# Half-size projection steps, an early copy of the turned maxima, and the causal mask added on VectorE

## The edit

The matmuls that added the mask go, with their operands; VectorE in attention a now does what it did in attention b, one fused add and maximum per head, with a row of mask values. Projections of q and k are made in two halves of 256 columns, those of v and the output in four, one at each even tick; the transposes stand at odd ticks. ScalarE copies the turned maxima out of `misc` into `m_turn` first and splits them from there, and TensorE then waits for that copy alone. Values go to a buffer `next_values` and are placed by GpSimd in two copies. In attention b the normalised input has a buffer of its own instead of sharing `x_res`. The store of a batch's result moves later in the DMA queue's order. In the net `z_round` is moved ahead of `h_add`. A DRAM tensor `bias_parts` is declared and not used by the code shown.

```diff
-COS_LAG, ROPE_LAG, ADD_LAG = 3, 4, 5
+COS_LAG, ROPE_LAG, ADD_LAG = 2, 4, 5
 HIGH_LAG = {True: 6, False: 1}
 LOW_LAG = {True: 7, False: 2}
 SCALE_TICK = {True: (7, 15), False: (9,)}
-LATE_TICK = 3
+FIRST_TICK, LATE_TICK = 19, 3
 RES_TICK = {True: (21, 23, 25, 27), False: (19, 20, 21, 22)}
-
-
-JOBS = ((1, "turn_max", (0, 1), 0),
+LHALF = L // 2
+
+
+JOBS = ((0, "item", (1, 1), 1),
+        (1, "turn_max", (0, 1), 0),
+        (2, "item", (2, 0), 1),
         (3, "turn_o", (1, 1), -1),
-        (4, "turn_heads", 0, -1),
-        (5, "turn_heads", 1, -1),
-        (7, "out", 0, -1),
+        (4, "item", (2, 1), 1),
+        (5, "turn_heads", 0, -1),
+        (6, "item", (3, 0), 1),
+        (8, "item", (3, 1), 1),
         (9, "turn_max", (1, 0), 0),
+        (10, "value", 0, 1),
         (11, "turn_o", (0, 0), 0),
-        (12, "item", 2, 1),
-        (14, "out", 1, -1),
-        (16, "item", 3, 1),
-        (18, "turn_max", (1, 1), 0),
+        (12, "value", 1, 1),
+        (13, "turn_heads", 1, -1),
+        (14, "value", 2, 1),
+        (16, "value", 3, 1),
+        (17, "turn_max", (1, 1), 0),
+        (18, "out", 0, -1),
         (19, "turn_o", (0, 1), 0),
-        (20, "value", 0, 1),
-        (21, "value", 1, 1),
-        (22, "turn_z", 0, 2),
+        (20, "out", 1, -1),
+        (21, "turn_z", 0, 2),
+        (22, "out", 2, -1),
         (23, "turn_z", 1, 2),
+        (24, "out", 3, -1),
         (25, "turn_max", (0, 0), 1),
-        (26, "item", 0, 2),
+        (26, "item", (0, 0), 2),
         (27, "turn_o", (1, 0), 0),
-        (30, "item", 1, 2))
+        (28, "item", (0, 1), 2),
+        (30, "item", (1, 0), 2))
...
-        z, res = (sb("z", [P, NT, D]), sb("res", [P, NT, D])) if rotary else (x_res, x_in)
+        z, res = sb("z", [P, NT, D]), sb("res", [P, NT, D]) if rotary else x_in
...
+                pool.affine_select(out=mask_row[:, :], in_=mask_row[:, :], compare_op=ALU.is_ge, fill=FAR,
+                                   base=L - P, pattern=[[-1, L]], channel_multiplier=1).then_inc(set_up, 1)
...
+            def place_first_values(p):
+
+                since(pool, pv_done, at(p, 16, -8))
+                pool.wait_ge(v_ready, at(p, NT, NT))
+                pool.sem_inc(pool_gate, 1)
+                pool.tensor_copy(values[:, :, 0:HT, 0:DH], next_values[:, :, 0:HT, :]).then_inc(first_ready, 1)
+
             def place_late_values(p):
 
+                pool.wait_ge(first_ready, p + 1)
                 since(pool, pv_done, at(p, 16, 0))
-                pool.wait_ge(v_ready, at(p, 2, 2))
                 pool.sem_inc(pool_gate, 1)
-                pool.tensor_copy(values[:, :, HT:H, 0:DH], late_values[:, :, :, :]).then_inc(late_ready, 1)
+                pool.tensor_copy(values[:, :, HT:H, 0:DH], next_values[:, :, HT:H, :]).then_inc(late_ready, 1)
...
-                    if rotary:
-                        since(dve, zt_done, at(p, DT, 0))
-                    else:
-                        since(dve, x_stored, at(p, 16, -32))
...
             def value_bias(p, k):
 
-                src = misc[:, :].rearrange("p (t h d) -> p t h d", t=2, h=H)
-                bv = bv_row[:, :].rearrange("p (h d) -> p h d", h=H)
                 if k == 0:
-                    since(dve, pv_done, at(p, 16, -8))
                     since(dve, late_ready, p)
-                dve.wait_ge(v_proj, at(p, 2, k + 1))
-                dve.tensor_tensor(values[:, 2 * k:2 * k + 2, 0:HT, 0:DH], src[:, :, 0:HT, :],
-                                  bv[:, 0:HT, :].unsqueeze(1).to_broadcast([P, 2, HT, DH]), ALU.add)
-                dve.tensor_tensor(late_values[:, 2 * k:2 * k + 2, :, :], src[:, :, HT:H, :],
-                                  bv[:, HT:H, :].unsqueeze(1).to_broadcast([P, 2, HT, DH]), ALU.add)\
-                    .then_inc(v_ready, 1)
+                dve.wait_ge(v_proj, at(p, NT, k + 1))
+                dve.tensor_tensor(next_values[:, k, :, :].rearrange("p h d -> p (h d)"), misc[:, 0:LHALF], bv_row[:, :],
+                                  ALU.add).then_inc(v_ready, 1)
 
             def score_max(b, s):
 
@@ -642,23 +648,18 @@
                 if not rotary and isinstance(p, int) and p == 0 and s % 8 == 0:
                     dve.wait_ge(table_loaded[2 * t + g], 16)
                 dve.wait_ge(s_done, n + 1)
-                if rotary:
-                    dve.tensor_reduce(out=top[:, g, :].rearrange("p (f c) -> p f c", f=2)[:, :, col],
-                                      in_=s_ps[:, :, 0:keys_of(qt)], op=ALU.max, axis=AX.X)\
-                        .then_inc(max_done, 1)
-                else:
-                    dve.sem_inc(gate, 1)
-                    for f in range(2):
-                        ins = dve.tensor_tensor_reduce(
-                            out=s_ps[:, f, :], in0=s_ps[:, f, :],
-                            in1=table[:, HT * t + 2 * hp + f, P * qt:P * qt + L], scale=1.0, scalar=-3.0e38,
-                            op0=ALU.add, op1=ALU.max, accum_out=top[:, g, HT * f + col:HT * f + col + 1])
-                    ins.then_inc(max_done, 1)
+                dve.sem_inc(gate, 1)
+                keys = keys_of(qt)
+                for f in range(2):
+                    added = mask_row[:, L - keys:L] if rotary else table[:, HT * t + 2 * hp + f, P * qt:P * qt + L]
+                    ins = dve.tensor_tensor_reduce(
+                        out=s_ps[:, f, 0:keys], in0=s_ps[:, f, 0:keys], in1=added, scale=1.0, scalar=-3.0e38,
+                        op0=ALU.add, op1=ALU.max, accum_out=top[:, g, HT * f + col:HT * f + col + 1])
+                ins.then_inc(max_done, 1)
...
             def max_low(p, t, g):
                 dve.wait_ge(m_high, at(p, 4, 2 * t + g + 1))
-                dve.scalar_tensor_tensor(out=m_parts[:, 1, :], in0=misc[0:2 * HT, 0:P], scalar=-1.0,
-                                         in1=m_parts[:, 0, :].bitcast(FP32), op0=ALU.mult, op1=ALU.subtract)\
+                dve.tensor_tensor(m_parts[:, 1, :], m_turn[:, :], m_parts[:, 0, :].bitcast(FP32), ALU.subtract)\
                     .then_inc(m_low, 1)
...
             def add_out(p, k):
                 if k == 0:
                     dve.wait_ge(res_loaded, at(p, 16, 16))
-                dve.wait_ge(out_proj, at(p, 2, k + 1))
-                dve.tensor_tensor(x_res[:, 2 * k:2 * k + 2, :], misc[:, :].rearrange("p (t d) -> p t d", t=2),
-                                  x_res[:, 2 * k:2 * k + 2, :], ALU.add).then_inc(out_added, 1)
+                dve.wait_ge(out_proj, at(p, NT, k + 1))
+                dve.tensor_tensor(x_res[:, k, :], misc[:, 0:LHALF], x_res[:, k, :], ALU.add).then_inc(out_added, 1)
...
-            def add_bias(p, i):
+            def add_bias(p, i, h):
 
                 kind, t = "qk"[i % 2], i // 2
-                act.wait_ge(proj_done, at(p, NI, i + 1))
-                if rotary:
+                act.wait_ge(proj_done, at(p, 2 * NI, 2 * i + h + 1))
+                if h == 0 and rotary:
                     since(act, cos_done, at(p, NI, i))
                     since(act, item_swapped, at(p, 32 * NI, 32 * i))
-                else:
+                if h == 0 and not rotary:
                     since(act, low_done, at(p, NI, i))
-                out, scale = (plain if rotary else qk)[:, :], 1.0
+                out, scale = (plain if rotary else qk)[:, LHALF * h:LHALF * (h + 1)], 1.0
                 if kind == "q" and not rotary:
-                    out, scale = out[:, ::-1], SCALE
-                act.activation(out, misc[:, :], ACT.Identity, bias=vec["b" + kind][:, t:t + 1], scale=scale)\
+                    out, scale = qk[:, LHALF * (1 - h):LHALF * (2 - h)][:, ::-1], SCALE
+                act.activation(out, misc[:, 0:LHALF], ACT.Identity, bias=vec["b" + kind][:, t:t + 1], scale=scale)\
                     .then_inc(item_copied, 1)
...
             def max_high(p, t, g):
+                n = at(p, 4, 2 * t + g)
+                since(act, m_low, n)
+                act.wait_ge(m_turned, at(p, 4, 2 * t + g + 1))
+                act.activation(m_turn[:, :], misc[0:2 * HT, 0:P], ACT.Copy, scale=-1.0).then_inc(m_copied, 1)
+                act.wait_ge(m_copied, at(p, 4, 2 * t + g + 1))
                 since(act, m_loaded[t if g else 1 - t][1 - g], at(p, 64, 64 if t or g else 0))
-                act.wait_ge(m_turned, at(p, 4, 2 * t + g + 1))
-                act.activation(m_parts[:, 0, :], misc[0:2 * HT, 0:P], ACT.Copy, scale=-1.0).then_inc(m_high, 1)
+                act.activation(m_parts[:, 0, :], m_turn[:, :], ACT.Copy).then_inc(m_high, 1)
...
-            def project(p, i):
+            def project(p, i, h):
 
                 kind, t = "qk"[i % 2], i // 2
                 pe.wait_ge(zt_copied, at(p, DT, DT))
                 for j in range(DT):
-                    ins = pe.matmul(misc[:, :], weight[kind][:, j, t * P:(t + 1) * P], zt[:, j, :],
+                    ins = pe.matmul(misc[:, 0:LHALF], weight[kind][:, j, t * P:(t + 1) * P],
```

(92 more changed lines are left out.)

37 lines of the change are left out of this document (11 added, 26 removed).

## What the kernel has to compute

```python
# attention a, on layernorm(layernorm(x) ...) with gamma and beta
q, k, v = heads(xn @ Wq + bq), heads(xn @ Wk + bk), heads(xn @ Wv + bv)
q, k = apply_rope(q), apply_rope(k)
scores = jnp.einsum('bhid,bhjd->bhij', q, k) / jnp.sqrt(jnp.float32(D_HEAD))
mask = jnp.tril(jnp.ones((L, L), jnp.float32))[None, None]
scores = scores * mask + (1.0 - mask) * -1000000000.0
probs = jax.nn.softmax(scores, axis=-1)
x + (einsum('bhij,bhjd->bhid', probs, v) merged) @ Wo + bo
...
# attention b
scores = jnp.einsum('bhqd,bhkd->bhqk', q, k) * scale + attn_mask[None]   # attn_mask = pos_bias[:, i - j + L - 1]
attn = jax.nn.softmax(scores, axis=-1)
```

## Where the time went without the edit

| | us |
|---|---|
| median of 3 runs (lowest to highest) | 3928.29 (3906.46 to 3947.19) |
| the profiled execution's own time | 3913.23 |
| its span in the profile | 3911.5 |
| TensorE matmul busy | 3321.3 (85%) |
| TensorE weight load busy | 1774.6 (45%) |
| VectorE busy | 2585.4 (66%) |
| ScalarE busy | 2054.3 (53%) |
| GpSimd busy | 979.5 (25%) |

### One profiled run, no edit

The page is one execution under the profiler, slowest core; times in us unless marked ns, Lnnn a source line. Parts: engine busy times, 40 slices in busy tenths (PEclk is TensorE's granted clock), DMA queues, the critical chain, the costliest instruction groups (busy, mean ns, idle before and its releaser), DMA issues. The chain is left out here.

```text
span 3911.5 us, 59522 instructions
## 1 busy us (share of the span) xinstructions
PE 3321.3 (85%) x16554; PEld 1774.6 (45%) x16554; DVE 2585.4 (66%) x5778; ACT 2054.3 (53%) x2985; POOL 979.5 (25%) x1116
## 2 busy tenths in 40 slices
PE   3889898888888899998588888888888877799999
PEld 1344444444443576676233333333333333566766
DVE  5456555555553899997366656566666663799997
ACT  2344444444443333332288878888888887233333
POOL 3345444445441222222110110011101100122222
PEclk9789888899897899999688989798899996899999
DMA  3454544544541111111533333333333330111111
GB/s 111 114 139 128 148 124 124 148 124 131 143 112 55 37 47 46 43 48 50 171 100 91 100 87 105 98 87 105 107 91 100 93 100 25 41 47 42 48 46 40
DMA packets 257677, 351.13 MB, mean 90 GB/s; under 512 B 25808, under 2 KB 148560, under 8 KB 257616
## 3 DMA queue, kind: packets, MB, share of 16 engines
q1 hardware_dynamic: 247376, 333.61, 30.3%
q10 hardware_dynamic: 10240, 16.79, 1.7%
HBM read 180.43 MB, written 150.99 MB: 85 GB/s over the span
## 5 line engine op out<-in xcount | busy, mean ns | idle before, releaser
L652 DVE CUSTOM_DVE_ANT_0 b_s_ps<-b_s_ps,b_table 128x512 f32<-128x512 f32 x1024 | 690.2, 716 | 401.2 <-PE b_s_ps L913 383.7
L646 DVE TENSOR_REDUCE a_top<-a_s_ps 128x2 f32<-128x256 f32 (+3 forms) x512 | 422.5, 825 | 341.7 <-PE a_s_ps L922 338.8
L784 ACT ACTIVATE a_probs<-a_st_ps 128x1024 f32<-128x1024 f32 (+3 forms) x512 | 348.2, 700 | 479.2 <-PE a_st_ps L943 457.3
L784 ACT ACTIVATE b_probs<-b_st_ps 128x1024 f32<-128x1024 f32 x512 | 519.7, 1015 | 152.0 <-PE b_st_ps L943 150.4
L773 ACT ACTIVATE b_st_ps<-b_table 128x1024 f32<-128x1024 f32 x512 | 526.3, 1028 | 14.3
L913 PE MATMUL b_s_ps<-b_k_stack,b_q_stack 48*128 48x512 f32 x1024 | 258.9, 502 | 221.4 <-DVE b_top L652 207.9
L1375 PE MATMUL f_down<-wd_t,f_h_t 128*128 128x256 f32 x1536 | 356.3, 382 | 5.9 <-DVE f_x_out L1249 4.2
L1352 PE MATMUL f_gate<-wgu_t,f_z_t 128*128 128x352 f32 x1024 | 350.5, 465 | 3.0 <-ACT f_z_t L1295 3.0
L1145 POOL TENSOR_TENSOR f_h_dq<-f_h_q,f_h_scale 128x704 f32<-128x704 f32 x128 | 177.7, 1388 | 688.4 <-DVE f_h_q L1223 688.4
L1356 PE MATMUL f_up<-wgu_t,f_z_t 128*128 128x352 f32 x1024 | 348.5, 463 | 0.0
L960 PE MATMUL b_o_ps<-b_probs,b_values 128*32 128x512 f32 x2048 | 333.6, 730 | 0.0
(11 more groups left out here) (170 smaller groups left out, 5166.5 us busy)
## 6 DMA issues: line engine op xcount, KB each, us to landing
qk_rows<-a_parts SPq DMA_DIRECT2D x192, 256.0 KB
qk_rows<-b_parts SPq DMA_DIRECT2D x192, 256.0 KB
a_q_stack<-qk_rows SPq DMA_DIRECT2D x128, 192.0 KB
a_k_stack<-qk_rows SPq DMA_DIRECT2D x128, 192.0 KB
b_q_stack<-qk_rows SPq DMA_DIRECT2D x128, 192.0 KB, 3.9
b_k_stack<-qk_rows SPq DMA_DIRECT2D x128, 192.0 KB, 3.9
a_swapped<-a_plain ACTq DMA_DIRECT2D x128, 128.0 KB, 3.8
a_x_in<-in_x SPq DMA_DIRECT2D x16, 512.0 KB, 6.4
```

The costliest lines, as they stand in the source:

```text
L646: dve.tensor_reduce(out=top[:, g, :].rearrange("p (f c) -> p f c", f=2)[:, :, col], in_=s_ps[:, :, 0:keys_of(qt)], op=ALU.max, axis=AX.X)\
L652: ins = dve.tensor_tensor_reduce(out=s_ps[:, f, :], in0=s_ps[:, f, :], in1=table[:, HT * t + 2 * hp + f, P * qt:P * qt + L], scale=1.0, sc ...
L784: act.activation(probs[:, ko % 2, 2 * pr:2 * pr + 2, first:L], st_ps[s % 2][:, :, first:L], ACT.Exp, scale=SCALE if rotary else 1.0).then_ ...
```

## Timing with the edit

The kernel now needs 3.9% less time.

| | before | after |
|---|---|---|
| median, us (lowest to highest) | 3921.55 (3906.46 to 3947.19) | 3772.43 (3763.94 to 3781.43) |
| span of the profiled execution, us | 3911.5 | 3762.2 |
| PE / PEld busy, us | 3321.3 / 1774.6 | 3226.4 / 1779.3 |
| DVE / ACT / POOL busy, us | 2585.4 / 2054.3 / 979.5 | 2696.1 / 2106.0 / 999.5 |

The ratio is 0.9614, with a 95% interval of 0.9555 to 0.9672: the kernel is 149 us faster.

A forecast was written before the change was run, and what follows sets the result against it. TensorE's queue was taken to limit attention a; in attention b ScalarE was busiest, with TensorE held up at shared-buffer jobs. 3928 less 15 (attention a), 50 (attention b) and 5 (net) gave 3858 us, range 3770 to 3960.

The forecast's parts named there:

- Attention b, 50 us: Attention b: two waits go and half projections stop delaying turned scores; 50 us off a stage of about 1370 us.
- two named waits: Attention b: the projection's wait for the split maxima, 16.1 us, and VectorE's for the store, 16.5 us, go.
- ScalarE's extra work: Attention b: an extra copy of the maxima and split bias additions, roughly 15 us in 800.
- Attention a, the mask: Attention a: some 150 us of TensorE mask matmuls saved, nearly all lost to a VectorE maximum costing 215 us more.
- VectorE's rise to nearly 80%: Attention a: VectorE goes from 58% to nearly 80% busy, with 0.42 us more in each of 512 blocks.
- Attention a, the rest: Attention a: early copy of the maxima and even steps still remove pauses; the stage put at 15 us less.
- The net, 5 us: The net: the change there gives about 5 us.
- The slower way: Attention a: maximum's loop sets a pace of 2.45 us instead of 2.24, adding 108 us, for 3980; slower given 0.18.

## Review

### Why the prediction had the direction right and the size wrong

The forecast was 3858 us, 70 us less; the kernel took 3772, 149 less and just above the lower end of the range. The main cause is in attention b, which became 113 us shorter (1477 to 1364 us). There all of TensorE's side jobs, the transposes and projections, go through one PSUM buffer in an in-order queue. Halved, placed at even steps where no probabilities are multiplied, and released by an early copy of the maxima, they no longer hold up the scores that ScalarE waits for. ScalarE's idle time in a step fell from 0.43 us (2.70 a step, 673 busy us in 296 steps) to 0.15 (2.45 a step, 752 us in 327). Each of the three is needed, as the changed kernel without it shows: without the early copy attention b took 1442 us in place of 1364, with whole jobs at every second even step 1457, with the half jobs at odd steps 1499.

Point by point:

- **Attention b, 50 us: the step that failed.** It was sized by two named waits, TensorE's for the split maxima (16.1 us in 800) and VectorE's for the store of a result (16.5 us), which come to 56 us over the stage. Their removal alone, in the kernel before, brought 30 us. That half projections would no longer delay the turned scores was said, but given no price of its own; the rest of the change, which holds the new table with halves and even steps, brought the other 83 us. The figures that bound it were ScalarE's waits for TensorE before the change, 87.6 us for turned scores and 26.3 us for projections in 800, or some 210 us over the 1477 us stage; they fell to 17.9 us. The stage was also taken as 1370 us long, where its first instructions put it at 1477. ScalarE's extra work, put at 15 us in 800, was about 21: the maxima and the biases take it 59.8 us, where the work of before would take 38.4 at the new pace.
- **TensorE's clock: no term in the sum.** In the loop of attention b the granted clock rose from 0.88 to 0.94. Without the early copy it was 0.91, and 34 of its 39 falls to 1.2 GHz in 800 us came in or just behind one of TensorE's 1.8 us waits for the split maxima. So a wait cost more than its own length. By an estimate from these figures the clock accounts for at most 0.17 of the 0.25 us that a step gained.
- **Attention a, the mask: the outcome right, its price too high.** With the mask put back on TensorE attention a was 9 us shorter, and the kernel took 3753.56 us, so TensorE's saved time was indeed lost again. But the fused maximum was put at 1.25 us a block, 0.42 more than before, and VectorE is busy with it for 1.01 us, 0.18 more: the 716 and 142 ns of an operation and its accumulator read were scaled and added up, though the read overlaps the next operation. VectorE's rise to nearly 80% was too high for the same reason, since 425 of 600 us are 71%. The mask matmuls had kept TensorE busy for 80.5 / 268 = 0.30 us a block, so by busy time alone the move should have gained; that it came out even was in part luck. Where the freed time went is shown only in part: TensorE's waits for the maxima were 16.0 us in 600 without the mask matmuls, against at most 2.2 with them. A TensorE that is busy for 537 of 600 us did not set the pace by its sum, since with the mask back it is busy for 544 and attention a is not longer.
- **Attention a, the rest: a little low, and close by luck.** 15 us less were forecast and 24 measured. The early copy alone, in the kernel before, shortened it by 26 us; the rest of the change with the mask still on TensorE took 8 more, and the mask's move gave back 9.
- **The net, 5 us: low.** It was 12 over both nets. In every run in which `z_round` stands ahead of `h_add` a net took 573 to 577 us, and 581 to 582 in the two without it; it is the only change inside the net. VectorE's wait for ScalarE's square, 6.6 us in 450 of the first net, is no longer among its waits.
- **The slower way, a pace of 2.45 us in attention a set by the longer maximum: not seen.** The pace there is 600 / 278.5 = 2.15 us after 2.24.

What stays open: the early copy and the own buffer of the normalised input in attention b were not run apart, so how they share 30 us there is unknown. The placing of values by GpSimd and the later store were not undone by themselves. Moving the table by a step also delays by a step what follows each job, so the 135 us that it cost in attention b are not the parity alone, though ScalarE's wait for stores of split parts grew by only 12.5 us in 800 (17.9 to 30.4). The 94 us that whole jobs cost in attention b were not separated from the clock that came with them (0.86 granted, against 0.94). In attention a whole jobs at the steps of 128 keys and at those of 512 keys differ by 262 us at a granted clock of 0.78 and 0.92; in blocks at 2.4 GHz throughout, 1.4 us of the 2.3 us in four blocks remain, which speaks for the place as the larger part.

### What to carry to other kernels

Where an in-order TensorE feeds another engine step by step, bound a change of its side jobs by the waits of the engine it feeds (some 210 us here, of which 113 were gained), not by the waits named at the side jobs (50 us were forecast from them). Spread the side jobs over the steps with the least other work, in pieces that fit, and release their common buffer by the first reader's copy, since the closer spacing makes each job wait for the one before (without the copy the same table gained nothing: 3929 us). Where steps differ in length, as under a causal mask, the step can matter more than the size: whole jobs beside the longest maximum made attention a 68 us shorter than half jobs at every even step, and beside the shortest 194 us longer, at a lower clock. In attention b, whose steps are all alike, whole jobs were slower at both places (1533 and 1457 us, against 1364). And before durations of operations on one engine are added up, look whether they overlap in the timeline: here 1.25 us were forecast for what takes 1.01.

### What the runs showed of the hardware that was not expected

The subtraction that splits the maxima reads two small SBUF tiles after the change, where before one of them was in PSUM. Its times (lowest, median, highest in ns) in attention a, from the view of the tile, before:

```profile
L660 DVE SCALAR_TENSOR_TENSOR a_m_parts<-a_misc,a_m_parts x33: 268/269/270, 410.6 to 984.8; 16x128 fp32r<-16x128 f32 x33
```

and after, in attention a and in attention b:

```profile
L662 DVE TENSOR_TENSOR a_m_parts<-a_m_turn,a_m_parts x35: 273/822/1189, 402.3 to 987.7; 16x128 fp32r<-16x128 f32 x35
```

```profile
L662 DVE TENSOR_TENSOR b_m_parts<-b_m_turn,b_m_parts x41: 273/275/281, 2211.4 to 2996.3; 16x128 fp32r<-16x128 f32 x41
```

The same operation takes 273 ns at best in both, but up to 1189 in attention a. It is not GpSimd's busy share that decides (303 of 600 us there, 103 of 800 in attention b), but whether a GpSimd operation is running when the subtraction begins. One that met one (start, duration):

```profile
435.83 1.27 POOL L518 TENSOR_TENSOR a_rope_c<-a_plain,a_cos 128x512 f32<-128x512 f32 x1
436.06 1.19 DVE L662 TENSOR_TENSOR a_m_parts<-a_m_turn,a_m_parts 16x128 fp32r<-16x128 f32 x1 [0.82 <-ACT a_m_parts L771]
```

Of the 35 in attention a, 27 began while a GpSimd operation ran. They took 304 to 1189 ns, and every one ended 139 to 144 ns after that operation did; the other 8 took 273 to 276 ns. In attention b none of the 41 met one. With one operand in PSUM it makes no difference: before the change all 33 ran beside a GpSimd operation, at 268 to 270 ns, and with the early copy taken out of the changed kernel the 24 of 32 that did took 273 to 279 ns. The Trainium skill, "SBUF — State Buffer", section "SBUF: two separate sides", says that a VectorE operation with two SBUF inputs and a GpSimd operation that reads SBUF exclude each other for a whole instruction. These times agree with that: the subtraction ends only behind the GpSimd operation. The price here was 27 such waits in 600 us of attention a; what they cost the kernel was not measured.
